# A fused attention and feed-forward block: the order of the first loads and masks, single scaling of the first chunks, and two more chunks multiplied as split halves

### What is the reference?

```python
qkv = x @ w_qkv.T + b_qkv                       # q, k, v: 16 heads of 8
scores = einsum('bhqd,bhkd->bhqk', q, k) / sqrt(8) + sliding_mask(S)   # |i - j| <= 8
ctx = einsum('bhqk,bhkd->bhqd', softmax(scores), v)
x = layernorm(x + ctx @ w_out.T + b_out)

def compose(logits, A, B):                      # A (32, d_in, 64), B (32, 64, d_out)
    vals, idx = top_k(logits, 32)
    return einsum('k,kir,kro->io', softmax(vals), A[idx], B[idx])

h = gelu(einsum('bsd,df->bsf', x, compose(fc1_logits, fc1_A, fc1_B)))
x = layernorm(x + einsum('bsf,fd->bsd', h, compose(fc2_logits, fc2_A, fc2_B)))
```

### What does the change do?

- The late load moves from the head of ScalarE's queue to SyncE's queue, behind the third batch and third chunk; each batch's x for the residual is loaded two chunks later.
- Six warming matmuls instead of eight.
- In each round the mask matmuls go ahead of the wait for queries and keys; for batch 0 they still wait for the second half of the queries.
- Chunks 0 to 3 and 8 to 15 are scaled singly instead of in pairs, and the semaphore counts chunks.
- Chunks 28 and 29 join the split ones, which makes twelve; chunks 30 and 31 are rounded and split one round later, at its head.
- ScalarE places the values of batch 0 in parts, around the exponentials, and those of batch 2 ahead of the rounding of chunks; in the two first rounds no chunk is rounded between the two exponentials.

```diff
-WARM = 8
+WARM = 6
-SPLIT_PAIRS = [i for i in range(7, PAIRS) if i % 2]
+SPLIT = [c for c in range(14, 2 * CH) if c % 4 >= 2 or c == 28 or c == 29]
+EARLY = [30, 31]
...
+        def split_in(b, early):
+            return [k for k, c in enumerate(SPLIT) if (c in EARLY) == early and c // 4 == (b + 1 if early else b + 2)]
...
             load_chunk(2)
+            sp.dma_start(late_sb[:, :], late).then_inc(late_loaded, 16)
+            load_chunk(3)
             load_xr(0)
-            for c in range(3, 2 * CH):
+            for c in range(4, 2 * CH):
                 load_chunk(c)
...
-                if c % 4 == 3 and c // 4 + 1 < B:
-                    load_xr(c // 4 + 1)
+                if c % 4 == 1:
+                    load_xr(c // 4)
...
             def scores(b):
                 if b == 0:
                     pe.wait_ge(masks_made, 4)
+
+                    pe.wait_ge(q0_placed, NQ)
                     pe.wait_ge(kx_cleared, 1)
                 else:
                     pe.wait_ge(shifted, 2 * b)
-                pe.wait_ge(qk_placed, (NQ + 1) * (b + 1))
-                if b == 0:
-                    pe.wait_ge(q0_placed, NQ)
                 for j in range(NQ):
                     r = slice(QB * j, QB * (j + 1))
                     pe.matmul(s_ps[:, j, :], pick_bf[r, :], band_bf[r, :, :], start=True, stop=False,
                               skip_group_check=True)
+                pe.wait_ge(qk_placed, (NQ + 1) * (b + 1))
...
             act.dma_start(xT[:, 0, HALO:HALO + S], xt[:, 0, :]).then_inc(xT_loaded[0], 16)
-            act.dma_start(late_sb[:, :], late).then_inc(late_loaded, 16)
...
-            place_v(0)
+            place_v(0, (0, 1))
             act.wait_ge(kx_cleared, 1)
 
             for b in range(-1, B - 1):
+                for k in split_in(b, True):
+                    round_chunk(k)
...
-                halves = [k for k, c in enumerate(split) if c // 4 == b + 2]
-                for k in halves[0:1]:
+                halves = split_in(b, False)
+
+                ahead = 1 if b >= 2 else 0
+                for k in halves[:ahead]:
                     round_chunk(k)
+                if b == -1:
+                    place_v(0, (2,))
                 exponentials(b + 1, 1)
-                for k in halves[1:]:
+                if b == -1:
+                    place_v(0, (3,))
+                if b == 1:
+                    place_v(b + 1)
+                for k in halves[ahead:]:
                     round_chunk(k)
...
-                if b >= 0:
+                if b >= 0 and b != 1:
                     place_v(b + 1)
...
-            scale_pair(0)
-            scale_pair(1)
+            scale_chunks(0, 1)
+            scale_chunks(1, 1)
+            scale_chunks(2, 1)
+            scale_chunks(3, 1)
             pool.wait_ge(rowb_made, 1)
             bias_x(0)
-            scale_pair(2)
-            scale_pair(3)
+            scale_chunks(4, PAIR)
+            scale_chunks(6, PAIR)
             pool.wait_ge(consts_made, 2)
             for b in range(B):
+                for k in split_in(b, True):
+                    split_chunk(k)
                 if b + 1 < B:
                     bias_x(b + 1)
-                for i in (2 * b + 4, 2 * b + 5):
-                    if i < PAIRS:
-                        scale_pair(i)
-                for k, c in enumerate(split):
-                    if c // 4 == b + 2:
-                        split_chunk(k)
+                for c in range(4 * b + 8, min(4 * b + 12, 2 * CH), PAIR):
+                    if b <= 1:
+                        scale_chunks(c, 1)
+                        scale_chunks(c + 1, 1)
+                    else:
+                        scale_chunks(c, PAIR)
+                for k in split_in(b, False):
+                    split_chunk(k)
```

### What did one profiled run look like?

One profiled execution on the slowest core, in us unless ns is written; L12 is line 12 of the kernel. 1 busy time (PEld: TensorE's weight loads), 2 busy tenths in 40 slices (PEclk: granted clock), 3 DMA queues, 4 the chain that ended last, 5 costly groups with the idle time before them and its releaser, 6 DMA issues.

```text
span 109.0 us, 4059 instructions
## 1 busy us (share of the span) xinstructions
PE 102.8 (94%) x1674; PEld 77.5 (71%) x1674; DVE 84.7 (78%) x199; ACT 75.7 (69%) x144; POOL 62.2 (57%) x102
## 2 busy tenths in 40 slices
PE   5999999999999999999999999999899999999940
PEld 2567583776668679488588777678678999898930
DVE  3295989947997999999999899999667267547281
ACT  3169959747699989989989989547992270805350
POOL 8772245242299789868959959920625720300980
PEclk9999999999999999999999999999999999999997
DMA  2899999887897888982000000000000001220033
GB/s 66 260 304 342 329 231 329 236 295 265 233 301 228 280 277 254 291 278 83 0 6 0 0 6 6 0 6 0 0 6 0 0 3 40 62 69 27 0 96 96
DMA packets 10673, 14.46 MB, mean 133 GB/s; under 512 B 1056, under 2 KB 6560, under 8 KB 10656
## 3 DMA queue, kind: packets, MB, share of 16 engines
q1 hardware_dynamic: 10096, 13.75, 40.1%
q10 hardware_dynamic: 560, 0.46, 1.4%
HBM read 13.16 MB, written 1.05 MB: 130 GB/s over the span
## 4 chain that ended last, share of the span: by engine, by line
PE 70%; DVE 12%; POOL 6%; issue 6%; ACT 3%; POOLq 1%
PE ps L429 15%; PE ps L447 10%; PE ps L363 9%; PE ps L387 5%; PE ps L398 4%; PE ps L344 4%; PE ps L458 3%; PE ps L334 3%; ACT vx L576 2%; DVE top L718 2%; PE ps L333 2%; PE ps L441 2%; PE ps L442 2%; PE ps L440 2%; PE ps L453 2%
## 5 line engine op out<-in xcount | busy, mean ns | idle before, releaser
L576 ACT ACTIVATE vx<-v_sb 32x512 f32<-32x512 f32 x32 | 21.3, 665 | 1.5 <-DVE v_sb L681 0.8
L429 PE MATMUL ps<-parts 128*128 128x512 f32 x44 | 21.7, 608 | 0.0
L718 DVE TENSOR_REDUCE top<-ps 128x16 f32<-128x768 f32 x16 | 15.1, 944 | 4.2 <-PE ps L363 4.1
L583 ACT ACTIVATE pr<-pr 128x768 f32<-128x768 f32 x16 | 13.5, 852 | 5.3 <-DVE pr L720 5.3
L887 POOL TENSOR_TENSOR widl<-parts,widh 128x512 fp32r<-128x512 f32 x10 | 12.8, 1284 | 6.0 <-ACT widh L591 6.0
L880 POOL TENSOR_TENSOR parts<-parts,wcol 128x256 f32<-128x256 f32 x16 | 9.7, 614 | 11.5 <-DMA parts<-in_weights 10.5
L563 ACT ACTIVATE qx<-ps,bqm,small_sb 128x256 f32<-128x256 f32 x28 | 13.5, 563 | 3.7 <-PE ps L363 3.6
L720 DVE TENSOR_TENSOR pr<-ps,top 128x768 f32<-128x768 f32 x16 | 15.3, 958 | 0.5
L363 PEld LDWEIGHTS ps<-kx,qx 32*128 32x128 f32 x512 | 15.4, 187 | 0.0
L603 ACT ACTIVATE hT<-ps 128x512 f32<-128x512 f32 x16 | 8.9, 601 | 9.2 <-PE ps L442 7.2
L726 DVE STREAM_TRANSPOSE pT<-pr 128x768 f32<-128x768 f32 x16 | 15.0, 944 | 0.4 <-ACT pr L583 0.4
(11 more groups left out here) (98 smaller groups left out, 185.3 us busy)
## 6 DMA issues: line engine op xcount, KB each, us to landing
parts<-in_weights SPq DMA_DIRECT2D x32, 320.0 KB, 4.1
xr<-in_x SPq DMA_DIRECT2D x8, 128.0 KB, 3.9
xT<-in_x_t SPq DMA_DIRECT2D x7, 128.0 KB, 4.4
out<-yo SPq DMA_DIRECT2D x3, 256.0 KB, 2.3
v_masks_sb<-in_v_masks SPq DMA_DIRECT2D x1, 200.0 KB, 3.7
late_sb<-in_late ACTq DMA_DIRECT2D x1, 192.0 KB, 3.6
wqkT<-in_w_qk_t SPq DMA_DIRECT2D x1, 128.0 KB, 3.2
xT<-in_x_t ACTq DMA_DIRECT2D x1, 128.0 KB, 3.4
```

The costliest lines, as they stand in the source:

```text
L429: mm = pe.matmul(w_ps, parts[:, c % RING, 0:D], parts[:, c % RING, D:], start=start, stop=stop, skip_group_check=True)
L576: act.activation(vx[r, b % 2, :, :, :, u, 0:HD].rearrange("p i w j d -> p (i w) j d"), v_sb[r, :, :].rearrange("p m (j d) -> p m j d", j=N ...
L583: act.activation(p, p, ACT.Exp).then_inc(exp_done, 1)
L718: dve.tensor_reduce(t3, s4, AX.X, ALU.max).then_inc(max_found, 1)
```

### How fast was the old version?

| what | before |
|---|---|
| median of three runs | 111.21 us (110.79 to 111.72) |
| the profiled execution's own time | 110.87 us |
| its span | 109.0 us |
| mean granted clock of TensorE | 0.994 |
| busy: TensorE, VectorE, ScalarE, GpSimd | 94%, 78%, 69%, 57% |
| weight chunks (320 KB each), from issue to landing | 4.1 us |

### What was predicted before the run?

TensorE was taken to bound the kernel up to about 55 us, then VectorE and ScalarE. Gains of about 0.6 us, less 0.1 at handovers, gave 111.2 - 0.5 = 110.7 us; predicted 110.6, range 109.5 to 111.7.

### Faster or slower?

New time over old: 1.032, so slower.

The changed kernel took 114.67 us (median of four runs, 114.31 to 115.04) against 111.05 us for the kernel before (four runs): a ratio of 1.032, with a 95% interval of 1.026 to 1.037. It is about 3.6 us slower. On the chips of the experiments some runs, above all of the kernel before, were disturbed; the ratios leave those out, the medians do not.

The account below looks back on a forecast made before the run.

Parts of the forecast that it names:

- ScalarE's new order: Placing the first values around the exponentials on ScalarE: shortens waits that TensorE did not show, counted as nothing.
- First term: At the start, six warming matmuls end about 0.90 us sooner, TensorE waits for data, and projections begin about 0.5 us earlier.
- the way to the other side: Projections from 5.57 to 7.51 us stay at 1.2 GHz, their 1.94 us doubling: about 112.6 us; slower by over 1%, 0.12.
- Second term: Masks ahead of the wait for keys cover the 0.11 us gap at 7.51 us; with First term about -0.6 us.
- Third term: Splitting chunks 28 and 29 saves TensorE 0.4 us near 72 us, where VectorE holds the chain: counted as nothing.

### Why was the prediction wrong?

The prediction forecast 110.6 us, a little faster; the kernel took 114.67 us. The main cause of the slowdown is one reordering: in the third round of the loop ScalarE places the values of batch 2 ahead of rounding chunks 14 and 15, and behind that GpSimd and TensorE come late. TensorE waits 2.76 us and then works at a lower clock. With the placing of batch 2's values put back behind the rounding, and the rest of the change kept, the kernel took 111.33 us (0.9945 of the kernel before); with that round's order alone put into the kernel before, it took 115.45 us (1.0335).

- **The step that failed: ScalarE's new order was put at nothing, because it would only "shorten waits that TensorE did not show".** The prediction spoke of the first batch's values and passed over those of batch 2, whose new place made TensorE wait for 2.76 us. They and an exponential now stand ahead of the rounding of chunks 14 and 15. The trace of the kernel before had the price: ScalarE's exponential takes 0.83 us and the placings 2.72, and GpSimd splits those chunks ahead of normalising batch 0, which ended at 35.60 us and was wanted at 36.86. A slack of 1.3 us met a delay of 3.9 (the normalising ended at 39.47 us), which leaves 2.6; TensorE's wait was 2.76 us. That an engine showed no wait said only that its suppliers were in time, not by how much.
- **The clock behind the wait.** Behind the 2.76 us gap the granted clock averaged 0.64 over 4.7 us, and the work there took 4.69 us instead of 2.95. With the gap filled by matmuls of zeros the clock stayed up, and the kernel took 113.62 us against 115.25 for the changed one beside it. Both filled traces had a quicker start, though; with that taken off they were 0.8 to 0.9 us ahead, about a quarter of the loss. VectorE, held by the same late normalising, kept the rest.
- **First term, 0.5 us from two fewer warming matmuls: the work did begin 0.85 us earlier (3.93 against 4.78 us), and in the trace of the changed kernel slow projections took it all back.** TensorE was expected to wait for the data of batch 0, but these landed 0.55 us earlier too, and it did not wait. The projection of batch 0's keys then took 0.85 us instead of 0.43, as at 1.2 GHz, and the masks began at 7.63 us against 7.62. So the slow clock named as the way to the other side did appear, without the gap that it was tied to, but it cost what had been won, not 1.9 us on top. With the values of batch 2 put back last and the same start, that projection took 0.43 us and the masks began at 6.78. In these traces the gain thus depends on when the matmuls become fast. The Trainium skill, "TensorE: Matmul & The Clock Gate", section "Part 1: The HAM clock gate", says that "the default state is throttled, and activity releases the throttle", and that the number of slow matmuls at the start differs between runs of one kernel. These traces agree in a small way: in two traces of the changed kernel the masks began at 7.63 and 7.82 us. The large difference, 0.85 against 0.43 us for the projection, stands between kernels, and the two kernels traced twice kept their value; what decides it stays open.
- **Second term, the masks ahead of the keys: held in direction.** The gap of 0.11 us ahead of the masks is gone; the size was not measured by itself.
- **Third term, two more split chunks counted as nothing: not settled.** TensorE comes to wait 0.5 us for a split chunk near 78.5 us, where the kernel before waited 0.3 us for values. In the changed kernel the delay only goes from 4.13 us (at the masks of batch 5, 54.00 against 49.87 us) to 4.28 (at the last batch's attention, 82.17 against 77.89). With batch 2's values put back, though, the trace is 0.87 us ahead of the kernel before where batch 0 is turned (36.16 against 37.03 us) and 0.76 behind at the last batch's attention (78.65 against 77.89), with a wait for a split chunk just ahead of it. Most of that was lost before the two chunks came up: where batch 2 is turned TensorE was already 0.51 us behind (55.53 against 55.02 us), after a stop of 0.72 us at 50.24 us for which the profile names no engine. What the two chunks cost by themselves was not run.
- **The sum, with the failed step taken out.** What is left of the change, with the values put back, gave 0.9945 of the time before (0.9899 to 0.999); the prediction had 110.6 from 111.21, which is 0.9945 too (its own sum gave 110.7). That agreement is luck, as the parts did not come as forecast: the start gave more in that trace, and what came behind it took more.

### What carries over to other kernels?

Before you move work forward on an engine off the chain, look at the work that now has to stand behind it. Follow what that work releases, through the in-order program of the next engine, to the engine that carries the chain, and compare the delay with the slack read from the timeline (finished here, wanted there). A wait on TensorE can cost more than its length, since the clock can fall behind it (here 2.76 us of wait, and 1.74 us more for the work behind it). When two engines feed one another in fixed orders, the producer's short job that others stand behind (here a rounding of 0.6 us) belongs ahead of the long job that nobody wants yet.

### What did the runs show of the hardware that was not expected?

- A single gap of 2.76 us in TensorE's work was enough for the granted clock to fall to 1.2 GHz behind it; filled with matmuls of zeros, whose results nobody used, the same stretch stayed at 1.00.
- With six warming matmuls from 1.19 us on, and the work following at once, the projections became fast at different moments in different traces: the masks of batch 0 began at 7.63 and 7.82 us in two traces of the changed kernel, at 6.95 and 6.88 in two with the wait filled, at 6.78 with the values put back last and at 7.68 with batch 0 normalised first, though these four kernels start alike. With eight, they began at 7.62 and 7.67 us in two traces.
- GpSimd did nothing else while it stood at a wait: it sat idle for 4.57 us in front of the split, although the statistics of batch 0, which the normalising behind it needs, were there by 31.2 us. The Trainium skill's page "TensorE: Matmul & The Clock Gate", in "Architectural detail: the array is 16× 32×32, not 1× 128×128", calls the queues of ScalarE and VectorE strictly first in, first out, and GpSimd's so for each of its Q7 cores. This trace agrees for GpSimd, with those 4.57 us; with normalising put ahead of the splits it was done at 33.69 us.
